# Whole node tiles of the first four blocks loaded, and block 0 gathered, ahead of the pass over tiles with far destinations, in a four-layer graph network kernel

**Profile.** The page is one execution under the profiler, slowest core; times in us unless marked ns, Lnnn a source line. Parts: engine busy times, 40 slices in busy tenths (PEclk is TensorE's granted clock), DMA queues, the critical chain, the costliest instruction groups (busy, mean ns, idle before and its releaser), DMA issues. The chain is left out here.

```text
span 5904.7 us, 126888 instructions
## 1 busy us (share of the span) xinstructions
PE 4216.3 (71%) x31459; PEld 3028.7 (51%) x31459; DVE 3357.7 (57%) x7332; ACT 3147.8 (53%) x8158; POOL 3390.3 (57%) x3469
## 2 busy tenths in 40 slices
PE   0089994499970899992995559999479876055574
PEld 0067773377750566662773236666357544045552
DVE  2834446677765423227888952323588788832256
ACT  0279997455655344442881224444268422855547
POOL 0866660466630655533886865555268698767720
PEclk6589996699985899996999979999789999577785
DMA  8666664655638444450334544444223332722224
GB/s 197 175 142 149 149 149 129 150 128 128 127 83 271 118 115 115 115 120 19 83 82 105 130 116 116 116 115 116 60 61 83 76 81 58 176 48 53 52 60 137
DMA packets 1393492, 665.07 MB, mean 113 GB/s; under 512 B 835537, under 2 KB 1341325, under 8 KB 1391594
## 3 DMA queue, kind: packets, MB, share of 16 engines
q1 hardware_dynamic: 1307980, 580.76, 39.5%
q0 software_dynamic: 64256, 65.93, 6.2%
q10 hardware_dynamic: 21124, 17.02, 1.0%
HBM read 393.69 MB, written 269.08 MB: 112 GB/s over the span
## 5 line engine op out<-in xcount | busy, mean ns | idle before, releaser
L870 POOL DMA_INDIRECT z_e<-h_d,src_i x784 | 768.9, 981 | 415.8 <-PE zTp_e L909 224.8
L1681 DVE COPY zT_l<-zTp_l 128x512 f32<-128x512 f32 x196 | 135.5, 692 | 956.8 <-PE alp_l L1599 684.6
L1656 ACT ACTIVATE leak_l<-tp_l,bcat 128x512 f32<-128x512 f32 x588 | 393.8, 687 | 508.9 <-PE tp_l L1611 484.8
L754 ACT ACTIVATE hot_e<-iota_n,rel 128x256 f32<-128x256 f32 x1176 | 500.9, 501 | 234.0 <-PE part_e L767 228.1
L784 DVE TENSOR_TENSOR acc<-acc,part_e 128x128 f32 x1176 | 335.8, 286 | 471.5 <-PE part_e L767 345.3
L870 POOL DMA_INDIRECT z_l<-g_d,src_i x392 | 386.0, 985 | 299.8 <-PE zTp_l L909 203.3
L767 PE MATMUL part_e<-z_e,hot_e 128*128 128x128 f32 x1568 | 282.3, 354 | 385.1 <-DVE acc L1378 187.0
L870 POOL DMA_INDIRECT z_l<-h_d,src_i x392 | 385.1, 982 | 298.3 <-PE zTp_l L909 201.5
L1661 ACT ACTIVATE leak_l<-tp_l,bcat 128x256 f32<-128x256 f32 x784 | 307.7, 475 | 350.4 <-PE tp_l L1618 350.4
L905 PE MATMUL zTp_e<-ident,z_e 128*128 128x128 f32 x784 | 173.4, 303 | 432.7 <-DMA z_e<-rest_d 432.7
L767 PEld LDWEIGHTS part_e<-z_e,hot_e 128*128 128x128 f32 x1568 | 260.5, 260 | 407.1 <-DVE acc L1378 187.2
(11 more groups left out here) (360 smaller groups left out, 11733.1 us busy)
## 6 DMA issues: line engine op xcount, KB each, us to landing
near_e<-near_d SPq DMA_DIRECT2D x784, 64.0 KB
near_l<-near_d SPq DMA_DIRECT2D x784, 64.0 KB
h_d<-h SPq DMA_DIRECT2D x84, 448.0 KB
near_d<-h SPq DMA_DIRECT2D x84, 448.0 KB
m_d<-m_m SPq DMA_DIRECT2D x196, 138.0 KB
relb_e<-rel_d SPq DMA_DIRECT2D x196, 128.0 KB, 3.4
z_e<-rest_d SPq DMA_DIRECT2D x196, 128.0 KB
relb_l<-rel_d SPq DMA_DIRECT2D x196, 128.0 KB
```

The source lines that it names most:

```text
L754: ins = self.nc.scalar.activation(self.hots[k][:, t, :], self.S["iota_n"][:, :], ACT.Abs, scale=-1.0, bias=self.S["rel"][:, ds(n * BLK + t ...
L870: self.nc.gpsimd.indirect_dma_start(out=self.z[n % RINGS][:, t, SIDES[t % 2]], out_offset=None, in_=self.table[:, :], in_offset=bass.Indir ...
L1656: nc.scalar.activation(leak[u % 2][:, q, :], tp[q][:, :], ACT.Relu, bias=bcat[:, 0, q:q + 1], scale=1.0 - SLOPE).then_inc(leak_ready, 1)
L1681: nc.vector.tensor_copy(zT[k][:, :], zTp[k][:, :]).then_inc(zT_ready, 1)
```

**Starting point.**

- time, median of 3 runs: 5907.03 us (5904.52 to 5908.39)
- the profiled execution: time, span: 5906.51 us, 5904.7 us
- busy share of the span: PE, DVE, ACT, POOL: 71%, 57%, 53%, 57%
- DMA, mean over the span: 113 GB/s
- `near` loads: 784 in the `_e` stages, 784 in the `_l` stages, 64 KB each

**Computes.**

```python
edge_index = jnp.stack([src, dst])          # dst is sorted, src is random
h = relu(layernorm(x)); x = x + L0(h, edge_attr, edge_weight, ...)   # gated messages
h = relu(layernorm(x)); x = x + L1(h, edge_weight1, src, dst, ...)   # two-layer MLP messages
h = relu(layernorm(x)); x = x + L2(h, edge_index, ...)               # two GATv2 attention layers
h = relu(layernorm(x)); x = x + L3(h, src, dst, ...)                 # graph convolution
# L0:  z = concat([x[dst], x[src], edge_attr]);  m = sigmoid(z @ W_f + b_f) * softplus(z @ W_s + b_s)
#      out = segment_sum(m * gate, dst) + x
```

**Patch.** The loads of `near` become a function of their own. For blocks 0 to 3 it is called at the head of `store_rest`, ahead of the semaphore increments there; for later blocks it stays in `load`. GpSimd gathers block 0 (`AHEAD = 1`) before `fetch_rest`, and the other blocks after it. The same edit of the GpSimd program is made in all the stages that use it.

```diff
+AHEAD = 1
     def store_rest(self, sp):
+        for n in range(RINGS):
+            self.load_near(sp, n, n)
         for k in range(RING):
             sp.sem_inc(self.rest_out[k], 16)
...
-    def gather(self, pool, gathered):
-
-        for n in range(NB):
+    def gather(self, pool, gathered, blocks):
+
+        for n in blocks:
             if n >= RINGS:
                 pool.wait_ge(self.z_used, n - RINGS + 1)
...
-    def load(self, sp, n, u):
-        k = u % RINGS
-        need(sp, self.z_used, n - RINGS + 1)
-        sp.dma_start(self.relb[k][:, :], ...).then_inc(self.relb_in[k], 16)
+    def load_near(self, sp, n, k):
         los = self.nc.values_load_multi_w_load_instructions(self.S["lo_i"][0:1, ds(n * BLK, BLK)], ...)[1]
         for t in range(BLK):
             sp.dma_start(self.near[k][:, t, :, :], self.S["near_d"][:, ds(los[t], WIN), :]).then_inc(self.near_in[k], 16)
+
+    def load(self, sp, n, u):
+        k = u % RINGS
+        need(sp, self.z_used, n - RINGS + 1)
+        sp.dma_start(self.relb[k][:, :], ...).then_inc(self.relb_in[k], 16)
+        if not isinstance(n, int) or n >= RINGS:
+            self.load_near(sp, n, k)
 
         sp.dma_start(self.z[k]..., self.S["rest_d"]...).then_inc(self.near_in[k], 16)
...
             def _(pool):
+                near.gather(pool, gathered, range(AHEAD))
                 near.fetch_rest(pool)
-                near.gather(pool, gathered)
+                near.gather(pool, gathered, range(AHEAD, NB))
```

More of the change, by code:

```diff
@@ L872, in gather @@
                     in_offset=bass.IndirectOffsetOnAxis(ap=self.S["src_i"][:, at:at + 1], axis=0)).then_inc(gathered[n % RINGS], 16)
-    def load(self, sp, n, u):
-        k = u % RINGS
-        need(sp, self.z_used, n - RINGS + 1)
-        sp.dma_start(self.relb[k][:, :], self.S["rel_d"][ds(n * BLK * P, BLK * P)].rearrange("(a e) -> a e", a=1).broadcast_to([P, BLK * P])).then_inc(self.relb_in[k], 16)
+    def load_near(self, sp, n, k):
         los = self.nc.values_load_multi_w_load_instructions(self.S["lo_i"][0:1, ds(n * BLK, BLK)], engines=(sp.engine,),
@@ L882, in load @@
             sp.dma_start(self.near[k][:, t, :, :], self.S["near_d"][:, ds(los[t], WIN), :]).then_inc(self.near_in[k], 16)
+    def load(self, sp, n, u):
+        k = u % RINGS
+        need(sp, self.z_used, n - RINGS + 1)
+        sp.dma_start(self.relb[k][:, :], self.S["rel_d"][ds(n * BLK * P, BLK * P)].rearrange("(a e) -> a e", a=1).broadcast_to([P, BLK * P])).then_inc(self.relb_in[k], 16)
+        if not isinstance(n, int) or n >= RINGS:
+            self.load_near(sp, n, k)
         sp.dma_start(self.z[k][:, :, :].rearrange("p (r t) c -> p r (t c)", t=2)[:, :, C:3 * C],
```

**Effect.** The kernel needs nearly the same time, 0.49% more.

The kernel became slower: 5933.64 us (5931.78 to 5938.35, 8 runs) against 5905.65 us (5902.46 to 5908.39, 8 runs), a ratio of 1.0049 with a 95% interval of 1.0038 to 1.006. The profiled execution has a span of 5935.0 us, 30.3 us more than before. Instructions, bytes and busy times are as they were (PE 4214.9 us against 4216.3, GpSimd 3387.0 against 3390.3), so the time is in waits.

What follows compares the result with a forecast made beforehand. The prediction took a serial chain at four stage starts as the bound: far-tile pass, SP's block 0 issues, first matmul. Gated 7, MLP 3.3, attention 13, less 6 saved, made +17 us, 5924 us, range 5909 to 5937.

Steps and rivals of the forecast that it cites:

- The stage starts are a serial chain: At four stage starts TensorE is idle; far-tile pass (about 24 or 35 us), SP's block 0 issues, first matmul run serially.
- GpSimd's first step waits for SP's semaphore increments: Start of the pass: 16 issues ahead of the increments, 9.7 us; delay 7 us in gated layer, 3.3 in MLP layer.
- In the attention stages the issues take 9.7 us: Attention stage starts: all 9.7 us counts, less contact with the scan's loads, so 6 to 7 us each, 13 in sum.
- The other half of the term: Attention stages: the pass, starting later, meets less of the scan's large loads, so the 9.7 us delay becomes 6 to 7.
- Taking 2.4 us of issues away ahead of block 0: Block 0's `z` load: 2.4 us saved, but `hotT` limits it to 1.0 to 1.5 us per stage, perhaps 2 in attention.
- The early gathers of block 0 hide in the wait for SP: Stage starts: GpSimd's early gathers of block 0 hide while it waits for SP's increments; no separate size given.
- From block 1 on, next to nothing is to be had: Blocks from 1 on: compute sets the pace, so what SP or GpSimd gain there is worth little; no size given.

**Why the prediction was right, and where it was too small.**

The main cause of the measured +28 us: the sync engine issues the 16 early node-tile loads ahead of the semaphore increments and the stores that the pass over far tiles waits for, so this serial pass starts 7.4, 3.2, 25.2 and 28.0 us later in its four stages. With the same loads issued by ScalarE the time was 5903.75 us, with only the early loads and no early gathers it was 5941.52 us, and with only the early gathers 5906.15 us.

- **The stage starts are a serial chain, and a delay of the pass counts in full.** Right in the main. The four starts grew by 37.1 us, of a span that grew by 30.3. In the first two stages nearly the whole delay of the pass reached the first matmul (6.3 of 7.4 us, 2.1 of 3.2); in the attention stages a shorter pass gave back a good part of it.
- **GpSimd's first step waits for SP's semaphore increments, and these now stand behind 16 issues, 9.7 us in sum.** Right in the gated and the MLP layer: the issues took 9.11 and 9.22 us there. A delay of 7 us in the gated layer was forecast and 7.4 came; in the MLP layer, where VectorE's own preparation hides the first 6.5 us, 3.3 was forecast and 3.2 came. The increments are only the first lock. With the increments put ahead of the loads the kernel still took 5921.41 us, and GpSimd idled 22.69 us in attention 1 until the pass's first stores had landed, as SP was still issuing loads. That second lock was not in the prediction.
- **In the attention stages the issues take 9.7 us, of which later contact with the scan's loads gives back some three.** This is the term that was mis-sized: the sum had 13 us for the two stages, and 31.2 us came (delays of 53.1 us, less 21.9 us by which the pass was shorter). The issues took 24.50 and 27.41 us. The issue cost had been read from a stretch where nothing else loaded, while here ScalarE's 15 loads of 200 KB run at the same time. With these loads held back until the early ones had landed the issues took 9.48 us and the kernel 5924.44 us. The other half of the term held, and was also larger than thought: a pass that starts after the node loads takes 24 us instead of 35. Delays of 25.2 and 28.0 us, less 11.2 and 10.7 us of shorter pass and 1.1 and 1.5 us at block 0, make the 12.8 and 15.8 us measured at the first matmul, where the forecast had 4 to 5 each. The Trainium skill, page "Perfetto Trace Analysis", section "DMA Instruction — HWDGE (DVE, Sync)", says that the profiled time of such an issue includes the generation of all its descriptors, and that more of them can be generated than fit into the descriptor buffer. That an issue must wait when the DMA engines empty that buffer slowly is an inference from this. The traces fit it, with 0.57 us per issue in the quiet stages and 1.5 to 1.7 us beside the node loads, but do not show the buffer.
- **Taking 2.4 us of issues away ahead of block 0 brings only 1.0 to 1.5 us, because `hotT` is needed too.** Right in kind, and a little less came: in the gated layer the first matmul starts 4.54 us after the first `relb` issue instead of 5.17, and its releaser changes from the DMA of `z` to VectorE's `hotT`. From the end of the pass (the next gather of a block) to the first matmul the gain was 0.6, 0.9, 1.1 and 1.5 us in the four stages, 4.1 us in sum, where the forecast had 6.
- **The early gathers of block 0 hide in the wait for SP.** Right: GpSimd had finished them and stood idle for 4.26, 4.20, 22.70 and 25.66 us when the increments came. Without that wait they do not hide. With the loads issued by ScalarE the pass began 3.1, 0, 2.5 and 2.3 us later than before the change. That took back more than the 4.8 us gained between the pass and block 0's matmul in that kernel, and is one reason why its time was only level with before, 0.9996 (0.9987 to 1.0006).
- **From block 1 on, next to nothing is to be had.** Slightly wrong. With the whole change the bodies were 9.0 us shorter in sum. In the kernel with only the early gathers they were 6.5 us shorter, with only the early loads 3.8 us longer, so most of it seems to come from GpSimd being one block ahead. Each of these is one trace, and the single stages scatter by a few microseconds, so the size is loose.

The forecast of 5924 us, in a range of 5909 to 5937, was 10 us short of the 5934 us measured: the starts were put 20 us too low and the 9 us by which the bodies became shorter were left out. That the time stayed in the range owes something to these two misses pulling against each other.

**What to carry to other kernels.**

Work moved "ahead of a wait" on a queue is moved ahead of everything the queue still has to do. Before hoisting loads, list what other engines need next from that sequencer (increments and stores included), and hoist them on an engine that owes nobody anything at that time. The same holds for GpSimd here: its early gathers stand ahead of the pass, and cost nothing only as long as the pass waits for something else. Read the cost of an issue in the stretch where it will stand, not where it stands now. And look at the second-latest input of the step that is to start earlier: it caps the gain.

**What the runs showed of the hardware.**

An issue from the sync engine is not a fixed cost. Sixteen issues of 64 KB took 9.10 to 9.50 us where no node loads were under way, and 23.34 to 27.41 us beside ScalarE's node loads (15 of 200 KB for the scan), in every kernel that had both at once. The DMA engines were not all busy then. The windows view of attention 1 after the change, from 1913 to 1933 us (busy time of PE, PEld, DVE, ACT and POOL, then granted clock, DMA share and GB/s) gives a mean share of 0.39 and 139 GB/s:

```profile
1913.00:1933.00 20.00, 0.00 (x0) 0.00 (x0) 0.00 (x0) 0.00 (x0) 1.36 (x3) 0.50 0.39 139
```

Each node load fills 25 partitions of 8 KB. The Trainium skill, page "DMA: Bandwidth & Descriptors", section "Why a DMA increments its semaphore by 16 and not by 1", says that such a DMA runs on the largest number of engines, at most 16, that divides the outer size of both its sides, and here that would be 5. The trace has no engine by engine view, but its packets agree. Each node load has 25 packets of 8 KB and 5 of 4 bytes, each `near` load 128 of 512 bytes and 16 of 4 bytes. In the kernel before, the node loads of attention 1 lasted 28.7 us; for 19.9 us of them exactly five of their packets were under way at once, and more than five for 0.4 us. Their queue held 27.2% of 16 engines over the 30 us from 1898 to 1928, 131 us of engine time, and on five engines that is 26 us each. That these five crowded engines hold up issues that need all 16 is an inference; a kernel with the node loads spread wider was not tried.

The order also matters. When ScalarE issued the 16 loads ahead of its own node loads, they took 9.38 us, and the node loads' issues 6.70 us, against 6.76 us before the change.
